# Loading x in three batches, computing the values on four array quarters into T's banks, and transposing the input in two lumps

**Trace summary.** The page is one execution under the profiler, slowest core; times in us unless marked ns, Lnnn a source line. Parts: engine busy times, 40 slices in busy tenths (PEclk is TensorE's granted clock), DMA queues, the critical chain, the costliest instruction groups (busy, mean ns, idle before and its releaser), DMA issues.

```text
span 8811.4 us, 330146 instructions
## 1 busy us (share of the span) xinstructions
PE 7720.8 (88%) x114183; PEld 6534.0 (74%) x114183; DVE 6290.0 (71%) x10883; ACT 6266.3 (71%) x12559; POOL 5757.1 (65%) x6421
## 2 busy tenths in 40 slices
PE   5888888889888889888988888988898888898886
PEld 4777777777777777777777777777777777777775
DVE  5577777777777777777777777777777777777776
ACT  2677777777777777777777777777777777777774
POOL 1466666666666666666666666666666666666666
PEclk8999999999999999999999999999999999999997
DMA  2455555555555555555555555555555555555553
GB/s 47 107 141 134 138 135 138 133 139 137 136 135 140 136 137 135 138 134 137 137 138 134 141 134 138 136 138 134 139 137 136 134 142 132 136 137 137 133 127 100
DMA packets 1965495, 1166.69 MB, mean 132 GB/s; under 512 B 1585936, under 2 KB 1839512, under 8 KB 1965459
## 3 DMA queue, kind: packets, MB, share of 16 engines
q1 hardware_dynamic: 1857747, 742.36, 37.4%
q0 software_dynamic: 107712, 423.86, 15.6%
HBM read 220.91 MB, written 216.28 MB: 50 GB/s over the span
## 4 chain that ended last, share of the span: by engine, by line
PE 54%; DMA 19%; SPq 9%; issue 7%; ACT 4%; POOL 4%; ACTq 2%; DVE 1%; POOLq 0%; DVEq 0%
DMA xsw<-xt 19%; PE ps_s L816 12%; PE ps_t L828 9%; PE ps_v L837 8%; PE ps_y L797 8%; SPq L288 7%; PE ps_y L854 7%; PE ps_pt L787 5%; PE ps_xt L773 3%; ACT xt L652 3%; SPq L290 2%; PE ps_bk L846 2%; POOL o_sb L381 1%; POOL n_sb L377 1%; ACTq L652 1%
## 5 line engine op out<-in xcount | busy, mean ns | idle before, releaser
L394 POOL TENSOR_TENSOR e_sb<-e_sb,sm 100x500 f32<-100x500 f32 x1650 | 1899.9, 1151 | 2155.6 <-DVE sm L590 2155.5
L816 PE MATMUL ps_s<-xbd,t_sb 128*100 128x100 f32 x16500 | 1902.9, 264 | 798.3 <-DMA xsw<-xt 786.3
L816 PEld LDWEIGHTS ps_s<-xbd,t_sb 128*100 128x100 f32 x16500 | 1627.5, 172 | 905.5 <-issue 831.5
L709 ACT ACTIVATE t_sb<-ps_t 128x500 f32<-128x500 f32 x1650 | 969.4, 587 | 1694.5 <-PE ps_t L828 1694.4
L602 DVE TENSOR_REDUCE mx<-ps_s 100x10 f32<-100x500 f32 x1650 | 1115.5, 676 | 921.1 <-PE ps_s L816 919.1
L587 DVE TENSOR_REDUCE sm<-e_sb 100x10 f32<-100x500 f32 x1650 | 1106.7, 671 | 677.6 <-ACT e_sb L725 633.1
L720 ACT ACTIVATE vbd<-ps_v 50x320 f32<-50x320 f32 x3300 | 1419.9, 430 | 92.2 <-PE ps_v L837 72.0
L837 PEld LDWEIGHTS ps_v<-wv,xbd 64*50 64x50 f32 x33000 | 1253.8, 130 | 267.1 <-issue 52.5
L797 PE MATMUL ps_y<-pt_sb,vbd 114*64 114x50 f32 x33000 | 1308.3, 226 | 0.0
L837 PE MATMUL ps_v<-wv,xbd 64*50 64x64 f32 x33000 | 1287.7, 225 | 0.0
L797 PEld LDWEIGHTS ps_y<-pt_sb,vbd 114*64 114x64 f32 x33000 | 1099.5, 138 | 217.2 <-issue 15.2
(11 more groups left out here) (109 smaller groups left out, 10004.3 us busy)
## 6 DMA issues: line engine op xcount, KB each, us to landing
yst<-yt SPq DMA_DIRECT2D x330, 625.0 KB, 4.0
xbd<-xt SPq DMA_DIRECT2D x660, 187.5 KB, 5.4
xsw<-xt SPq DMA_DIRECT2D x660, 187.5 KB, 5.5
a_sb<-a_tab SPq DMA_DIRECT2D x1650, 64.0 KB, 2.8
xbd<-xt SPq DMA_DIRECT2D x660, 125.0 KB
xsw<-xt SPq DMA_DIRECT2D x660, 125.0 KB
xin<-in_x,x_idx POOLq DMA_INDIRECT x660, 3.9
out_y<-o_sb,o_idx POOLq DMA_INDIRECT x660
```

What stands on the lines that cost most here:

```text
L394: nc.gpsimd.tensor_tensor(v, v, r, ALU.mult).then_inc(S["e_norm"], 1)
L816: last = nc.tensor.matmul(ps_s[0:TOK, q * TOK:(q + 1) * TOK], t_sb[:, BUF3[b], q, :, :].rearrange("p r i -> p (r i)"), xbd[:, b, q, :, :]. ...
```

**Old kernel.**

| what | value |
|---|---|
| time, median of three | 8797.77 us (8794.0 to 8802.44) |
| the profiled execution | 8813.26 us, span 8811.4 us |
| granted TensorE clock, mean | 0.951 |
| TensorE matmul busy | 7720.8 us (88%) |
| VectorE busy | 6290.0 us (71%) |
| ScalarE busy | 6266.3 us (71%) |
| GpSimd busy | 5757.1 us (65%) |
| chain that ended last | TensorE 54%, DMA 19% (all of it `xsw<-xt`), SyncE's queue 9% |

**Computes.**

```python
keys   = einsum('bfe,eo->bfo', x, W_key)
values = einsum('bfe,eo->bfo', x, W_Value)
querys = einsum('bfe,beo->bfo', x, W_Query[domain])
attn   = softmax(einsum('bihd,bjhd->bhij', q, k) / sqrt(32))
out    = einsum('bhij,bjhd->bihd', attn, v) + einsum('bfe,eo->bfo', x, W_Res)
out    = relu(out)
out    = layernorm(out) * gamma[domain] + beta[domain]
```

**Modification.**

- x is loaded in three batches an iteration (chunks 0 and 1, 2 and 3, 4) where there were two (chunks 0 to 2, 3 and 4), each with its own wait on `v_mm`; for each batch four DMAs are issued.
- The values of a chunk's five pairs are computed on all four 64x64 quarters of the array where they had used two: pairs 0 to 2 from the upper half of the rows, pairs 3 and 4 from the lower. They are written into the free columns of the two banks that hold T, so that T's eviction also waits for the values of the chunk before. `vbd` gets a sixth pair that isn't used, and each of the two value copies moves 384 elements a partition, not 320.
- The input's ten transposes are written in two lumps of five over two banks (`ps_v`'s old bank is the second), and emptied by two copies; there were three lumps of four, three and three.

```diff
@@ -44,10 +44,11 @@
 HW_ = W // 2
 RING = 2 * NP
 ROUND = float(3 << 22)
-XT_LUMPS = [(0, 4), (4, 3), (7, 3)]
+XT_LUMPS = [(0, 5), (5, 5)]
+V_PAIRS = [(0, 1, 2), (3, 4)]
 BK_LUMPS = [(0, 3), (3, 3), (6, 4)]
-X_LOADS = [(0, 3), (3, 5)]
-X_LOAD_OF = [0, 0, 0, 1, 1]
+X_LOADS = [(0, 2), (2, 4), (4, 5)]
+X_LOAD_OF = [0, 0, 1, 1, 2]
 BUF3 = [0, 1, 2, 0, 1]
 AGO3 = [2, 2, 5, 3, 3]
 NB3 = [2, 2, 1]
@@ -123,18 +124,21 @@
         def sem(name):
             return ctx.enter_context(nc.semaphore(name))
 
-        ps_s, ps_pt, ps_v, ps_y, ps_bk, ps_xt = (
+        ps_s, ps_pt, ps_y, ps_bk = (
             ctx.enter_context(nc.psum_tensor(n, [P, 512], F32))
-            for n in ("ps_s", "ps_pt", "ps_v", "ps_y", "ps_bk", "ps_xt"))
+            for n in ("ps_s", "ps_pt", "ps_y", "ps_bk"))
         ps_t2 = ctx.enter_context(nc.psum_tensor("ps_t2", [P, 2, 512], F32))
+        ps_xt = ctx.enter_context(nc.psum_tensor("ps_xt", [P, 2, 512], F32))
         ps_t = ps_t2[:, 0, :]
 
-        a_banks = [(ps_t2[:, 1, :], ps_xt), (ps_y, ps_bk)]
+        ps_v = ps_t2[:, :, HW_:HW_ + 3 * E].rearrange("p r (q e) -> p r q e", e=E)
+
+        a_banks = [(ps_xt[:, 0, :], ps_xt[:, 1, :]), (ps_y, ps_bk)]
 
 
         ident = sb("ident", [P, P])
         perm_id = sb("perm_id", [P, P])
-        wv = sb("wv", [P, E])
+        wv = sb("wv", [P, 2, E])
         a_tab = sb("a_tab", [P, D, H, E])
         wres = sb("wres", [P, P])
         three2 = sb("three2", [P, 1])
@@ -151,7 +155,7 @@
 
         gdom = e_sb[P - 1:P, :, :, :].rearrange("p u g j -> p (u g j)")[:, 0:NG].bitcast(I32)
         pt_sb = sb("pt_sb", [P, 3, W])
-        vbd = sb("vbd", [P, U, PC, H, 2, HD])
+        vbd = sb("vbd", [P, U, PC + 1, H, 2, HD])
         yt = sb("yt", [P, F, RING])
         yst = sb("yst", [P, FI, NP])
         c_sb = sb("c_sb", [P, 2, FI, 2, E])
@@ -258,8 +262,9 @@
                 for r in range(H):
                     h = r ^ s
                     c0 = r * E + s * HD
-                    sp.dma_start(wv[s * E:(s + 1) * E, r * HD:(r + 1) * HD],
-                                 w_v[:, h * HD:(h + 1) * HD]).then_inc(S["wvr_in"], 16)
+                    for k in range(2):
+                        sp.dma_start(wv[k * E:(k + 1) * E, s, r * HD:(r + 1) * HD],
+                                     w_v[:, h * HD:(h + 1) * HD]).then_inc(S["wvr_in"], 16)
                     sp.dma_start(wres[s * E:(s + 1) * E, c0:c0 + HD],
                                  w_res[:, h * HD:(h + 1) * HD]).then_inc(S["wvr_in"], 16)
             sp.dma_start(gb_sb[0:D, 0, :], ln_scale).then_inc(S["gb_in_s"], 16)
@@ -302,10 +307,13 @@
                                      ).then_inc(a_in[u], 16)
                     if "front" in on and u == 1:
 
-                        sp.wait_ge(S["xt_ev"], t // ITS * (ITS * 3))
+                        sp.wait_ge(S["xt_ev"], t // ITS * (ITS * 2))
                         sp.sem_inc(S["sp_go"], 1)
-                        ge(sp, S["v_mm"], (t - 5) * U - 2)
+                        ge(sp, S["v_mm"], (t - 5) * U - 3)
                         load_x(t, 0)
+                    if "front" in on and u == 3:
+                        ge(sp, S["v_mm"], (t - 5) * U - 1)
+                        load_x(t, 1)
                     if u == 3 and "bk" in on:
                         j = t - 11
@@ -316,7 +324,7 @@
                                                       bass.ds(j // ITS % 2 * NP, NP)]).then_inc(S["y_in"], 16)
                     if "front" in on and u == 4:
                         ge(sp, S["v_mm"], (t - 5) * U)
-                        load_x(t, 1)
+                        load_x(t, 2)
 
             over(sp, {"front": FRONT, "seventh": (6, 7), "bk": BK,
                       "first bk": (11, 12)}, body)
@@ -634,7 +642,7 @@
                 last.then_inc(S["act_c"], 1)
 
             act.wait_ge(S["act_c"], 2 + D)
-            act.wait_ge(S["wvr_in"], 8 * 16)
+            act.wait_ge(S["wvr_in"], 12 * 16)
             act.sem_inc(S["setup_act"], 1)
             act.wait_ge(S["gdom_in"], 32)
             act.wait_ge(S["setup_dve"], 2)
@@ -642,16 +650,17 @@
             def x_out(t, g, on):
 
                 f0, nf = XT_LUMPS[g]
-                act.wait_ge(S["xt_mm"], t * 3 + g + 1)
+                act.wait_ge(S["xt_mm"], t * 2 + g + 1)
                 if "lag" in on and g == 0:
 
                     act.wait_ge(S["rt_mm"], (t - 5) * U)
                     act.wait_ge(S["t_mm"], (t - 5) * U)
                     for b in range(len(X_LOADS)):
                         act.wait_ge(xb_in[b], (t - 5) * 64)
+                xv = ps_xt[:, :, :].rearrange("p a (f q) -> p q (a f)", f=4)
                 nc.scalar.activation(
                     xt[:, bass.ds(t // ITS % 2 * NP, NP), bass.ds(t % ITS * FI + f0, nf)],
-                    ps_xt[:, 0:nf * NP].rearrange("p (f q) -> p q f", f=nf), ACT.Copy).then_inc(S["xt_ev"], 1)
+                    xv[:, 0:NP, 0:nf], ACT.Copy).then_inc(S["xt_ev"], 1)
 
             def square(k, s):
@@ -685,7 +694,7 @@
                     if "xt" in on and u == 1:
 
                         act.wait_ge(S["x_in"], (t + 1) * 32)
-                        ge(act, S["xt_mm"], t * 3)
+                        ge(act, S["xt_mm"], t * 2)
                         nc.scalar.activation(
                             xint[0:NP, :, :, :].rearrange("p f s e -> p s f e"), xin[0:NP, :, :, :], ACT.Copy
                         ).then_inc(S["xc_done"], 1)
@@ -700,11 +709,10 @@
                                              ).then_inc(S["rs0_done"], 1)
                     if "xt" in on and u == 3:
                         x_out(t, 0, on)
-                    if "xt" in on and u == 4:
-                        x_out(t, 2, on)
                     if "front" in on:
                         c, b = chunk(t, u), BUF3[u]
                         act.wait_ge(S["t_mm"], c + 1)
+                        ge(act, S["v_mm"], c)
                         ge(act, S["s_mm"], c - AGO3[u] + 1)
                         nc.scalar.activation(t_sb[:, b, :, :, :],
                                              ps_t2[:, :, 0:HW_].rearrange("p r (q i) -> p q r i", q=PC),
@@ -718,8 +726,8 @@
                         for s in range(2):
                             r = slice(s * E, s * E + F)
                             last = nc.scalar.activation(
-                                vbd[r, b, :, :, s, :],
-                                ps_v[r, 0:PC * E].rearrange("p (q h d) -> p q h d", q=PC, h=H), ACT.Copy)
+                                vbd[r, b, :, :, s, :].rearrange("p (g q) h d -> p g q h d", g=2),
+                                ps_v[r, :, :, :].rearrange("p g q (h d) -> p g q h d", h=H), ACT.Copy)
                         last.then_inc(S["v_ev"], 1)
                         act.wait_ge(S["sub_done"], c + 1)
                         nc.scalar.activation(e_sb[0:TOK, b, :, 0:F], e_sb[0:TOK, b, :, 0:F], ACT.Exp
@@ -749,6 +757,8 @@
             pe.wait_ge(S["setup_dve"], 2)
             pe.wait_ge(S["w_in"], 16)
             pe.wait_ge(S["wk_in_s"], 16)
+
+            nc.tensor.matmul(ps_t2[:, 1, HW_ + 2 * E:HW_ + 3 * E], ident[:, :], ident[:, 0:E], start=True, stop=True)
             for d in range(D):
                 nc.tensor.transpose(ps_t[0:E, d * E:(d + 1) * E], wq_in[:, d, :], ident[0:E, 0:E])
             nc.tensor.transpose(ps_pt[0:E, 0:E], wk_in, ident[0:E, 0:E]).then_inc(S["wt_ps"], 1)
@@ -768,9 +778,9 @@
             def x_turn(t, g):
 
                 f0, nf = XT_LUMPS[g]
-                ge(pe, S["xt_ev"], t * 3 + g)
+                ge(pe, S["xt_ev"], t * 2 + g)
                 for f in range(nf):
-                    last = nc.tensor.transpose(ps_xt[:, f * NP:(f + 1) * NP],
+                    last = nc.tensor.transpose(ps_xt[:, f // 4, f % 4 * P:f % 4 * P + NP],
                                                xint[0:NP, f0 + f, :, :].rearrange("p s e -> p (s e)"),
                                                ident[0:NP, 0:NP])
                 last.then_inc(S["xt_mm"], 1)
@@ -831,11 +841,14 @@
                     if lagged(on, u, 1):
 
                         b = (u - 1) % U
-                        for q in range(PC):
-                            for s in range(2):
-                                k = slice(s * E, (s + 1) * E)
-                                last = nc.tensor.matmul(ps_v[s * E:s * E + F, q * E:(q + 1) * E],
-                                                        xbd[k, b, q, s, :], wv[k, :], start=True, stop=True)
+                        for i in range(3):
+                            for r in range(2):
+                                for e in range(2):
+                                    if i < len(V_PAIRS[r]):
+                                        q, k = V_PAIRS[r][i], slice(r * E, (r + 1) * E)
+                                        xs = xbd[k, b, q, e, :] if r == e else xsw[k, b, q, :]
+                                        last = nc.tensor.matmul(ps_v[e * E:e * E + F, r, i, :], xs, wv[k, e, :],
```

(5 more changed lines are left out.)

**Predicted.** TensorE was taken to set the pace, stopped by the arrival of x. 8798 - 786 (wait for x) - 300 (clock) - 200 (values) + 300 (new waits, late loads) = about 7810, leaned to 7740 us, range 7450 to 8120.

**Outcome.** Run time went down by 7.2%.

The changed kernel takes 8164.12 us (8163.26 to 8167.56) against 8799.43 us, a ratio of 0.9279 (95% interval 0.9263 to 0.9295): 635 us less, where about 1060 had been predicted.

A forecast was written before the change was run, and what follows sets the result against it.

The forecast's parts named there:

- new waits: On TensorE, T's eviction and value copies end close to the next scores, the wide copy holds longer: 200 us added.
- values on four quarters: TensorE's values, 0.55 us a chunk, may shrink by 0.2 us, at most 330 us over 1650 chunks; 200 us counted.
- wait for x: TensorE's scores wait 786 us for x's loads; nearly all should go, with 100 us of loads still late.
- clock: TensorE's granted clock falls with the waits for x, roughly 0.9 us an iteration; some 300 us should mostly return.
- outcome on the other side: Coupling of ScalarE and TensorE adds over 0.7 us to each of 1650 chunks: about 8850 us; slower 0.04.

**Why the prediction was too low.**

The prediction was 7740 us (7450 to 8120), the measured time 8164. It took TensorE to set the pace after the change too, added up what TensorE would save, and counted 200 us of new waits. **The main cause of what was measured: the three batches bring the whole gain, 742 us when made alone (8064 against 8806 us), and the rest of the change loses 100 of it, because with x in time a loop through all the engines sets the pace: what the faster values save on it is taken back by T's eviction waiting for them, and the two lumps lengthen it.** The parts, in spans of the profiled executions (us):

| kernel | span | TensorE busy | idle |
|---|---|---|---|
| before | 8811.4 | 7720.8 | 1090.6 |
| three batches alone | 8062.4 | 7543.8 | 518.6 |
| and the values on four quarters in T's banks | 8053.4 | 7309.0 | 744.4 |
| and two lumps (the whole change) | 8165.8 | 7272.6 | 893.2 |

**The step that failed is that of the new waits.** From the first line to the last, the wait for x fell by 763 us (686 had been forecast) and TensorE's busy time by 448 (500, clock and values together); but TensorE's other idle time grew by 565 us, where 200 had been counted. 436 us of that is one wait that the prediction did not name, that of the probabilities' transposes for GpSimd.

- *The wait for x, 786 us, would go but for some 100: right.* It is 133 us with the batches alone and 24 in the whole change. The mechanism was the predicted one: with two batches put back the whole rest of the change took 8827 us, and the wait was 648 us again.
- *The clock would give back 300 us: too much.* The work of TensorE with the batches alone is the same as before, and its busy time falls by 177 us (mean granted clock 0.951 to 0.979). The estimate made one pair of iterations (clock 1.00 and 0.94) stand for the whole run by way of its mean clock, and put that mean at about 0.96; with the measured 0.951 the same working would have given over 400 us. With the batches alone, moreover, the clock does not come back entirely, since the wait at each end of a block is left; in the whole change, where it is 1.00 over the middle of the run, the scores, T and the residual, whose work is the same, are busy 176 us less than before (3976 against 4153 us). How much of the time at the lower level fell on idle time was not resolved.
- *The values on four quarters would be worth 200 us: right for TensorE's work, wrong for the time.* TensorE's busy time does fall, by 235 us from the second to the third line of the table, and its idle time rises by 226. TensorE was no longer the limit. With the batches alone an iteration took 23.15 us, and with the values on quarters too 23.17.
- *New waits of 200 us, where T's eviction waits for the values and the value copies hold up the next scores: there, but not where the time was decided.* In all likelihood the scores of one step in five did wait for the value copies, 0.25 us each time and 87 us in all (82 of them without a releaser in the profile). But behind these scores the transposes of the probabilities had to wait for GpSimd all the same. Those waits were 438 us in all, 2 before.
- *What sets the pace is a loop through all the engines.* It runs so: TensorE's scores and T in the fourth step, then in ScalarE's order T's eviction, the copy of the transposes and the value copies ahead of the exponentials, VectorE's sums, and GpSimd's block of three normalizations with the layer norm's scaling between them; then TensorE's transposes of the probabilities and the steps up to the next scores. The stretches of one iteration, from start to start (us):

| from | to | batches alone | and values | whole change | second lump moved |
|---|---|---|---|---|---|
| last transposes of the block | scores of the fourth step | 6.00 | 5.78 | 5.89 | 5.89 |
| these scores | their step's exponentials | 4.53 | 4.98 | 5.63 | 3.69 |
| exponentials | GpSimd's block | 1.66 | 1.66 | 1.66 | 1.69 |
| GpSimd's block | its last transposes | 10.96 | 10.75 | 10.77 | 11.50 |
| | the iteration | 23.15 | 23.17 | 23.95 | 22.77 |

  The values on four quarters save 0.22 us in the first line, one stage of values of 0.44 us for 0.66, and 0.21 in the block, where GpSimd had waited for VectorE. They lose 0.45 in the second: T's eviction starts 1.07 us after T's matmuls instead of 0.72, since it waits for the values, and the value copies take 0.96 us instead of 0.87. So this coupling, which the prediction had in mind, did cost something like 150 us over 330 iterations, and the saving paid for it. What the values would bring without it was not run.
- *What lengthens the loop is the two lumps.* They put five transposes ahead of T in one step, and a copy of five ahead of the value copies. With three lumps put back an iteration fell from 23.94 to 23.17 us, 0.65 of it between scores and exponentials, and the kernel to 8055 us; with only the second copy moved behind the exponentials it fell by 0.61 us, for 0.64 us that were moved; with transposes and copy both moved out of that stretch the kernel took 7948 us. Over 330 iterations 0.77 us is 254 us. The net cost of 109 is less, it seems, because two lumps are done sooner at the end of each block of five iterations, where the next x waits for the last of them: that wait is 147 us with three lumps and 24 with two.
- *Why more could not be had by one cut.* With GpSimd's addition of beta left out, 1180 us of its work, the kernel gained 163 us, and a wait of 221 us for VectorE came up. The other parts of the loop stand close behind. With the second lump moved, the stretch from scores to exponentials is 1.94 us shorter than in the whole change, and 0.73 us of that is lost in GpSimd's block, which in that order waits for VectorE's layer-norm product.

The prediction's outcome on the other side, 0.7 us for each of 1650 chunks, is 1155 us and would lead from 7740 to 8895 us, not 8850; it did not come.

**What to carry to other kernels.**

When a wait that ends in TensorE is removed, its length is not the gain. With the batches alone 653 us of the wait for x went and TensorE's work took 177 us less as the clock came back, but other idle time grew by 81 us. List the work of the other engines that ran under the wait, above all any queue that mixes work of the loop with other work, and ask how far that stands behind. From then on a saving counts only if it lies on the loop, and only by what it does not add there: TensorE was busy for 94% of the span with the batches alone, and 235 us less of its work, with T's eviction now waiting for it, turned into 226 us more idle time. The Trainium skill, page "Perfetto Trace Analysis", section "Identifying the Most-Contended Engine", warns that the matmul busy share is not a good measure of how close a kernel is to roofline. The traces agree: from the kernel before to the whole change the share only went from 88 to 89%, while the time fell by 7%. Between two instructions of the loop on an in-order engine, other work cost nearly its full length in every round here, as the copy of 0.64 us did (0.61); both halves of that lump's work put elsewhere gained twice as much in all (216 us against 100).

**What the runs showed of the hardware.**

- GpSimd's normalization takes 1.02 us when nothing hinders it, and 1.68 in the changed kernel when VectorE's layer-norm product (two inputs from SBUF) begins 0.02 us before it. In the order that the batches alone give, one of the two normalizations goes first, by 0.06 us, and takes 1.02 us, and VectorE's product takes 1.64 us where it otherwise takes 0.83. Two rows of VectorE in that kernel:

```profile
4026.94 0.83 DVE L579 TENSOR_TENSOR n_sb<-c_sb,rstd 125x640 f32<-125x640 f32 x1
...
4031.86 1.64 DVE L579 TENSOR_TENSOR n_sb<-c_sb,rstd 125x640 f32<-125x640 f32 x1 [0.20 <-POOL o_sb L384]
```

  The Trainium skill, page "SBUF — State Buffer", section "Who interferes with whom", says that a VectorE instruction with two SBUF inputs contends with a GpSimd instruction that reads SBUF, and that the order of issue decides who is blocked. These rows agree: whichever starts second is longer, by 0.6 to 0.8 us. The two clashes in GpSimd's block make 1.3 us of its 10.7 in the changed kernel. With the second lump moved GpSimd went first both times in the iteration looked at and took 1.03 us, and VectorE's product took 1.4 and 1.6 us, for which GpSimd then waited 0.9 and 0.8 us; a kernel without clashes was not run.
- A chunk's twenty value matmuls of 64x50 by 64 on all four quarters take 0.44 us where on two quarters they took 0.66 (from their start to that of the next stage, both at clock 1.00): a third less, not half.
- A wait also costs the overlap of neighbouring stages. Three rows of TensorE in the changed kernel:

```profile
4002.94 0.59 PE L867 MATMUL ps_y<-xt,wres 128*128 x2
4003.36 0.59 PE L797 MATMUL ps_pt<-ident,e_sb 100*114 100x100 f32 x5
...
4031.34 0.59 PE L867 MATMUL ps_y<-xt,wres 128*128 x2
```

  Without a wait the transposes start 0.42 us after the residual. Behind the second of these residuals they start at 4032.27, 0.93 us after it, with a listed wait of 0.34 us for GpSimd. That is 0.51 us lost; here the listed wait is a lower bound of the delay.
